# A three-engine pipeline over eight batches: the last full step is reordered on TensorE and ScalarE, and one rounding moves from VectorE to GpSimd

**Trace summary.** How to read it: one execution, slowest core, us unless ns; L and a number is a source line. 1 busy time by engine, 2 the same in 40 slices (tenths; PEclk the granted TensorE clock), 3 DMA queues, 4 the chain that set the end, 5 groups by cost and what they waited for, 6 DMA issues and landing times.

```text
span 251.7 us, 4471 instructions
## 1 busy us (share of the span) xinstructions
PE 235.2 (93%) x1512; PEld 147.9 (59%) x1520; DVE 212.2 (84%) x374; ACT 204.1 (81%) x356; POOL 167.1 (66%) x160
## 2 busy tenths in 40 slices
PE   7988899999999999899999999999999999998794
PEld 4743477777867777657567354454545545364563
DVE  3888889898878787484799998998999999899874
ACT  4665864868686868889999999998989989899630
POOL 5044524689899897596855769959195591936954
PEclk9999999999999999999999999999999999999999
DMA  5900000004040404030021004040202020020053
GB/s 189 382 2 3 1 0 3 1 0 86 0 83 4 85 0 83 3 65 19 3 56 28 3 0 86 3 83 0 83 4 83 1 69 17 3 83 0 19 193 126
DMA packets 22247, 12.28 MB, mean 49 GB/s; under 512 B 17248, under 2 KB 21600, under 8 KB 21968
## 3 DMA queue, kind: packets, MB, share of 16 engines
q1 hardware_dynamic: 21952, 11.73, 17.2%
q10 hardware_dynamic: 272, 0.26, 0.3%
HBM read 3.60 MB, written 4.19 MB: 31 GB/s over the span
## 4 chain that ended last, share of the span: by engine, by line
PE 26%; ACT 25%; DVE 23%; issue 13%; POOL 9%; DMA 1%; ACTq 1%; SPq 0%; POOLq 0%; another core or an unknown queue 0%; DVEq 0%
PE bank L416 8%; DVE r L1471 7%; POOL pre L1136 7%; ACT hid L862 5%; ACT xn L750 4%; ACT pre L839 4%; ACT hid L870 4%; PE bank L513 3%; PE bank L393 3%; DVE pre L1461 2%; DVE stats L1329 2%; POOL st L1083 2%; PE bank L587 2%; DVE bank L1297 2%; ACT wa L830 1%
## 5 line engine op out<-in xcount | busy, mean ns | idle before, releaser
L513 PE MATMUL bank<-xs_t,w1t 128*128 128x512 f16 x256 | 60.4, 379 | 1.4 <-DVE pre L1461 0.5
L1136 POOL TENSOR_TENSOR pre<-pre,wa 128x511 f32<-128x511 f32 x24 | 29.9, 1273 | 32.0 <-DVE pre L1461 32.0
L513 PEld LDWEIGHTS bank<-xs_t,w1t 128*128 128x128 f16 x256 | 23.4, 98 | 29.2 <-DVE pre L1461 2.1
L1076 POOL TENSOR_TENSOR hid<-hid,count 128x1024 f32<-128x1024 f32 x15 | 35.1, 2360 | 7.4 <-ACT hid L728 7.4
L1461 DVE SCALAR_TENSOR_TENSOR pre<-bank,cws,pre 128x511 f32<-128x511 f32 x48 | 33.8, 738 | 3.6 <-ACT pre L839 3.4
L839 ACT ACTIVATE pre<-bank,cb,cws 128x512 f32<-128x512 f32 x48 | 35.5, 799 | 0.9 <-PE bank L513 0.4
L1471 DVE TENSOR_REDUCE r<-hid 128x512 f32<-128x4096 f32 x8 | 35.3, 4411 | 1.0 <-ACT hid L870 1.0
L393 PEld LDWEIGHTS bank<-v_blk,hid 128*128 128x128 f32 x256 | 31.0, 192 | 5.7 <-DVE y_norm L1317 3.3
L862 ACT ACTIVATE hid<-pre 128x1024 f32<-128x1024 f32 x24 | 28.6, 1196 | 4.8 <-POOL pre L1136 4.8
L393 PE MATMUL bank<-v_blk,hid 128*128 128x68 f32 x256 | 31.6, 274 | 0.7 <-DVE y_norm L1317 0.6
L416 PE MATMUL bank<-wp,y_t 128*128 128x256 f32 x128 | 32.0, 380 | 0.0
(11 more groups left out here) (167 smaller groups left out, 502.1 us busy)
## 6 DMA issues: line engine op xcount, KB each, us to landing
out<-h SPq DMA_DIRECT2D x6, 512.0 KB, 2.9
hid<-in_w SPq DMA_DIRECT2D x2, 1024.0 KB, 7.7
wa<-in_w_attn SPq DMA_DIRECT2D x1, 768.0 KB, 4.6
out<-h SPq DMA_DIRECT2D x2, 256.0 KB, 2.5
wp<-in_w_proj SPq DMA_DIRECT2D x1, 256.0 KB, 8.9
out<-h SPq DMA_DIRECT2D x2, 128.0 KB, 2.4
out<-h ACTq DMA_DIRECT2D x1, 256.0 KB, 2.7
shared<-in_emb SPq DMA_DIRECT2D x1, 128.0 KB, 2.1
```

Of the source, the lines that this page charges most:

```text
L513: mm = nc.tensor.matmul(bank[c % 4][:, :], w1t[:, j, c * P:(c + 1) * P], xs_t[:, b, a, :, j, :], start=(j == 0 and a == 0), stop=(j == DC ...
L1076: nc.gpsimd.tensor_tensor(e, e, count[:, r:r + 1, :].broadcast_to([P, 2, T]), ALU.mult).then_inc(s["weighted"], 1)
L1136: nc.gpsimd.tensor_tensor(pre[:, c % 4, 1:T], pre[:, c % 4, 1:T], side[SIDE.index(c)][:, 1:T], ALU.add).then_inc(side_added[c], 1)
```

**Starting point.**

| what | before |
|---|---|
| time, median of 3 (lowest to highest) | 252.68 us (252.61 to 252.92) |
| the profiled execution: its time, its span | 253.45 us, 251.7 us |
| busy share: PE, DVE, ACT, POOL | 93%, 84%, 81%, 66% |
| granted clock of TensorE | 0.998 |
| ScalarE's copy of the scale row (L877, at 230.95) | 0.69 us |
| ScalarE's two `silu_last` (L870, at 234.64) | 1.32 us |
| GpSimd's rounding of a pair (L1148, at 233.33) | 2.15 us |
| VectorE's rounding of three pairs (L1501, at 231.67) | 3.48 us |
| `turn_top` of the last batch (L540) starts at | 240.66 us |

**Reference program.**

```python
def bit_linear(x, w):
    xq = x + jax.lax.stop_gradient(act_quant(x) - x)      # row scale = 127 / max|row|, rounded to int8 levels
    wq = w + jax.lax.stop_gradient(weight_quant(w) - w)   # ternary weights
    return jnp.einsum('bsd,hd->bsh', xq, wq)
h = bit_linear(x, w1)                    # 256 -> 1024
h = depthwise_conv1d(h.transpose(0, 2, 1), conv_w, conv_b)   # three taps along the tokens
h = jax.nn.silu(h.transpose(0, 2, 1))
return bit_linear(h, w2)                 # 1024 -> 256; its row scale needs the maximum over all 1024 channels
```

**Patch.** In the last full step, `copy_chunk` of batch 7 moves ahead of `middle_tap` of chunks 4 and 5. TensorE makes chunks 6 and 7 of batch 7, and then `turn_top` of batch 6. `convolve` of batch 7 stands ahead of `spread_scale` of batch 6. The first half of `contract` of batch 5 goes behind that. Of batch 6, GpSimd rounds pairs 0 and 1, and VectorE pairs 2 and 3. `put_o` of the second half of batch 4 goes behind the silus of batch 7. VectorE's order is otherwise unchanged.

```diff
@@ TensorE
             def contract(b, r, u):
                 pe.wait_ge(s["hid_rounded"], 3 * b + 3)
-                pe.wait_ge(s["pool_rounded"], b + 1)
+                pe.wait_ge(s["pool_rounded"], b + 1 + (b == B - 2))
                 wait(pe, o_copied[u], b)
@@
-            for i in range(B - 2):
+            for i in range(B - 3):
                 feed(i, i % 2)
+            convolve(B - 2)
+            contract(B - 4, 0, 1)
+            for c in range(2, HC):
+                expand(B - 1, c)
+            turn_top(B - 2)
             convolve(B - 1)
+            spread_scale(B - 2, 0)
+            contract(B - 3, 1, 0)
             contract(B - 3, 1, 1)
             contract(B - 2, 0, 0)
             contract(B - 2, 0, 1)
@@ ScalarE
-            for i in range(B - 3):
+            for i in range(B - 4):
                 feed(i, i % 2)
+            middle_tap(B - 1, 1)
+            middle_tap(B - 1, 0)
+            silu_last(B - 2, 0, 0)
+            silu_last(B - 2, 0, 1)
+            output_scale(B - 4, 0)
+            put_o(B - 4, 0, 0)
+            silu(B - 1, 1, 0)
+            for c in range(2, 4):
+                left_tap(B - 1, c)
+            for c in range(2, 4):
+                middle_tap(B - 1, c)
+            for c in range(4, 6):
+                left_tap(B - 1, c)
+            copy_chunk(B - 1, 0)
+            copy_chunk(B - 1, 1)
+            for c in range(4, 6):
+                middle_tap(B - 1, c)
+            silu(B - 1, 1, 1)
+            copy_scale(B - 2)
             silu_last(B - 1, 1, 0)
             silu_last(B - 1, 1, 1)
+            silu(B - 1, 1, 2)
+            put_o(B - 4, 0, 1)
             output_scale(B - 3, 1)
             put_o(B - 3, 1, 0)
             put_o(B - 3, 1, 1)
@@ GpSimd
             for i in range(B - 3):
                 feed(i, i % 2)
+            round_pooled(B - 2, 0, 1)
             finish(B - 4)
@@ VectorE, feed
                 if live[1]:
-                    for q in range(1, HC // 2):
+                    for q in range(1 + (i + 1 == B - 2), HC // 2):
                         round_hidden(i + 1, 1 - par, q)
```

More of the change, by code:

```diff
@@ L557, in spread_again, with rounded @@
                 mm.then_inc(s["hs_again"], 1)
-            def rounded(r, c, t):
-                if c // 2 == POOL_PAIR:
-                    v = hid_q[r][:, 2 * POOL_PAIR:2 * POOL_PAIR + 2, :].rearrange("p c t -> p (c t)")
+            def rounded(r, c, t, pairs=1):
+                q = c // 2
+                if q < pairs:
+                    v = hid_q[r][:, 2 * q:2 * q + 2, :].rearrange("p c t -> p (c t)")
                     return v.rearrange("p (t k) -> p k t", k=2)[:, c % 2, t * P:(t + 1) * P]
@@ L575, in contract @@
                     for c in range(HC):
-                        mm = nc.tensor.matmul(o, rounded(r, c, t), w2t[:, c, :],
+                        mm = nc.tensor.matmul(o, rounded(r, c, t, 1 + (b == B - 2)), w2t[:, c, :],
                                               start=(c == 0), stop=(c == HC - 1))
@@ L585, in contract_last @@
                     if c == 2 * POOL_PAIR:
-                        pe.wait_ge(s["pool_rounded"], B + t)
+                        pe.wait_ge(s["pool_rounded"], B + 1 + t)
                     mm = nc.tensor.matmul(bank[t][:, 0:D], rounded((B - 1) % 2, c, t), w2t[:, c, :],
@@ L881, in copy_again @@
                 act.wait_ge(s["hs_again"], 1)
-                act.wait_ge(s["pool_rounded"], b)
+                act.wait_ge(s["pool_rounded"], b + 1)
                 nc.scalar.activation(scale_row, bank[4][:, :], ACT.Copy).then_inc(s["scale_ready"], 1)
@@ L1137, in add_side, with round_pooled @@
                                         ALU.add).then_inc(side_added[c], 1)
-            def round_pooled(b, r):
-                q = POOL_PAIR
+            def round_pooled(b, r, q=POOL_PAIR):
                 v = hid[:, r, 2 * q:2 * q + 2, :].rearrange("p c t -> p (c t)")
@@ L1497, in round_hidden @@
                 dve.wait_ge(s["scale_ready"], b + 1)
-                if q == (POOL_PAIR == 0):
+                last = b == B - 2
+                if q == 1 + last:
                     for u in range(2):
@@ L1501, in round_hidden @@
                 V.tensor_tensor(hid_q[r][:, 2 * q:2 * q + 2, :], pair(r, q), bank[5][:, :].unsqueeze(1).broadcast_to([P, 2, T]),
-                                ALU.mult).then_inc(s["hid_rounded"], 1)
+                                ALU.mult).then_inc(s["hid_rounded"], 1 + (last and q == HC // 2 - 1))
             def round_last(t):
```

**After the run.** New time over old: 1.0125, so slower.

The changed kernel takes 256.07 us (median of 6; 255.26 to 257.42) against 252.94 us before (also six executions, the first three of which are the 252.68 above): ratio 1.0125, 95% interval 1.0086 to 1.0164. It is slower. Its executions lie at two levels: three at 255.3 with a mean granted clock of TensorE of 0.999 or 1.0, three at 256.8 to 257.4 with 0.992 or 0.993. The median lies between the levels, where no execution was. The profiled one is of the upper level (256.84 us, span 255.1).

What follows compares the result with a forecast made beforehand. The tail was taken to hang on the last batch's maximum, turning, scale and contraction; contractions behind the late copy-out move the last turning from 240.66 to 244.2, +3.5 us, giving 256.2 us, range 254.4 to 257.2.

Steps and rivals of the forecast that it cites:

- The step that the chunk copies can't move up: Chunks 6 and 7 need banks freed by VectorE's right taps behind batch 6's maximum; second copy ends near 231.0, not 231.15.
- The step that the turning and the spreading slip: TensorE: batch 6's turning slips from 227.66 to 230.3, its scale's spreading from 230.06 to 234.1.
- The step that the copy-out, now behind all silus, releases the contractions: TensorE: batch 5's second half contraction waits for batch 4's copy-out, 237.65 plus 0.84, so 238.5.
- the +3.5 us to the last turning: TensorE: three half contractions from 238.5 end at 244.1; last turning starts at 244.2 instead of 240.66, shifting all behind it.
- The sum ahead of the copy-out: ScalarE: copied scale ready near 235.5, two last silus (1.32) and one silu of a pair (1.19), to about 237.7.
- The step that failed: TensorE's pieces in the tail: the prediction gives their times without any term for a fallen clock.
- 256.2: Whole kernel: the predicted time in us, range 254.4 to 257.2, slower at 94%.
- The step that GpSimd stays just ahead: GpSimd: two roundings of 2.15 to 239.9, then adds to about 246, staying just ahead of its last rounding.
- The rival that would have made it faster: Bank waits let chunks 6 and 7 through about 2 us sooner, VectorE's saved 1.16 us counts: 251.8 us; faster 3%.

**Why the prediction was right in its side and time, and where its sum was off.**

The main cause is TensorE's new order. On the kernel before, that order alone gave 255.4 to 255.6 us at full clock and 256.7 to 257.3 where the clock fell, against 252.9; the full change gave 255.3 and 256.8 to 257.4. The order puts the turning of batch 6's maximum behind chunks 6 and 7 of the last batch and the spreading of its scale behind the convolution. With TensorE's order alone the scale was copied 14.5 us after a common point of the traces (the start of batch 4's second half contraction), against 10.9 before; the rounding, the last silus, the last maximum and the contractions all hang on it. So the order by itself is enough for the loss. It is not the only cause inside the change: with the turning and the spreading put back in the changed kernel, only 0.5 us came back at full clock (254.7 us), as ScalarE's new order still held the scale's copy to 13.0 us after the common point, and the copy-out of batch 4 behind the silus, and GpSimd's second pair, held the contractions.

- **The step that the chunk copies can't move up, since the chunks wait for VectorE's taps behind batch 6's maximum, was right.** Chunks 6 and 7 of the last batch started 8.2 us after the common point in both kernels. Putting the copies first only made ScalarE wait for the chunks (1.3 and 0.3 us at full clock, 2.1 and 1.0 where it fell) and held back two taps that were ready; ScalarE's order alone cost 1.0 us (253.81 against 252.85).
- **The step that the turning and the spreading slip was right, and each was placed too late.** At full clock, in the changed kernel with only the rounding as before, the turning was at 9.9 and the spreading at 13.5 after the common point; the forecast had 10.2 and 14.0.
- **The step that the copy-out, now behind all silus, releases the contractions, was right.** TensorE waited 1.99 us for it. But that wait was not the only one of its size: with the copy-out put back alone, the next contraction waited 1.55 us for GpSimd's second pair instead, and the kernel took 256.4 us.
- **The mis-sized term is the +3.5 us to the last turning.** At full clock, in the changed kernel with only the rounding as before, it measured +2.6 (23.1 us after the common point against 20.6). About 0.7 is in the end of the copy-out (17.75 after the common point, forecast 18.4), and 0.3 in what follows it to the turning, three half contractions above all (5.4 us, forecast 5.7, though three times half of its own 3.65 us is 5.5). The sum ahead of the copy-out has a slip that did no harm: a copied scale at 235.5, two last silus of 1.32 us together and one silu of 1.19 us give 238.0, not 237.7. From the end of the scale's copy to the end of those silus it measured 2.25 us, less than the 2.5 us of the two added, as these pieces overlap on ScalarE.
- **The step that failed: TensorE's clock has no term.** The prediction counts every TensorE piece at full clock. In three of six executions the mean granted clock was 0.992 or 0.993 instead of 0.999 or 1.0. The profiled one of them shows where: the granted clock was 0.97 over the 2.83 us in which TensorE, left without batch 5's contraction, had nothing to do, and 0.53 over chunks 6 and 7 right behind it (near the lower level, 1.2 GHz, against 2.4); the chunks took 3.48 us instead of 1.90. The Trainium skill, "TensorE: Matmul & The Clock Gate", Part 1, has TensorE's clock gated to half rate when the engine has been idle; the trace of that execution agrees, with 0.53 behind the idle stretch. In two other kernels with a stretch of 2.8 us, the profiled executions kept the full clock.
- **That 256.2 met the median was luck.** It lies between the two levels, 255.3 and about 257.0, and matches neither: an overestimate of 0.9 us, and a missing term of 1.5 to 2.1 us in half of the executions, met near the median of 256.07, which is itself the middle between one execution of either level.
- **The step that GpSimd stays just ahead was right for the changed kernel.** With the second pair given back to VectorE there, the kernel took 255.3 and 256.5 us. By itself, on the kernel before, the pair cost 0.4 us, since GpSimd needs 2.15 us for what VectorE does in 1.16 us: batch 6's contraction waits for GpSimd, and the last maximum waits for a silu, not for VectorE's rounding. The Trainium skill, "GPSIMD Engine Reference", section 3.1, has a two-input elementwise add that is 1.96 times slower on GpSimd than on VectorE; for the product here the ratio was 1.85.
- **The rival that would have made it faster** (chunks 6 and 7 in about 2 us sooner) had nothing behind it: their start did not move.

The costs of the parts don't add up. ScalarE's order alone cost 1.0 us and the second pair alone 0.4, but both together, without TensorE's order, gave 256.6 us: the pair, started 1.6 us later than in the kernel before, left TensorE idle for 3.7 us, and the clock fell in all four executions. TensorE's order alone already costs the whole. What remains open is how much of the second level comes from the length of the idle stretch: no run changed that length and nothing else. Giving the first idle stretch its contraction back did not keep the clock up: TensorE was then idle for 3.7 us in a later place, and three of four executions had a fallen clock (255.2 us at full clock, 256.8 to 258.3 otherwise).

**What to carry to other kernels.**

Before moving a piece up in a fixed queue, look for what releases it: if that release doesn't move, everything behind the piece is held back instead, here middle taps on ScalarE and a scale on TensorE. The short pieces on the chain to a scale (0.6 us each here) belong ahead of long work that nothing hurries for. Count also what fills the gaps: a contraction that was on no path kept TensorE busy, and with it and the turning moved out of the gap, half of the executions ran on a lower clock for a while. Putting the contraction back opened a gap elsewhere, so it is the longest gap of the whole order that has to be looked at.

**What the runs showed of the hardware that was not expected.**

One kernel can have executions at two levels when TensorE has an idle stretch among its otherwise dense work. The longest such stretch in each profiled run, and the executions with a mean granted clock under 0.995:

| kernel | longest idle stretch | executions with a fallen clock |
|---|---|---|
| before | 1.3 us | 1 of 33 |
| second pair alone | 1.8 us | 0 of 10 |
| ScalarE's order alone | 1.9 us | 0 of 10 |
| changed, scale's TensorE pieces put back | 2.2 us | 1 of 4 |
| changed, copy-out put back | 2.8 us | 4 of 4 |
| changed; changed without the second pair; TensorE's order alone | 2.8 us | 3 of 6; 2 of 4; 2 of 4 |
| changed, first half contraction put back | 3.7 us | 3 of 4 |
| ScalarE's order and second pair | 3.7 us | 4 of 4 |

In each of the four profiled executions with a fallen clock it fell behind the longest stretch, and the cost lands on what comes there: chunks 6 and 7 took 3.48 us for 1.90, the second half contraction of batch 5 3.51 for 1.91, and batch 6's contraction 5.32 for 3.65. Rows at an equal stretch differ in how often the clock fell, so the stretch alone doesn't decide it. The kernel before is not quite free of it either: the one execution with 0.993 took 253.77 us. That the stretch brings the fall is read from this order of events; the lengths of stretch come from one profiled execution of each kernel.
